# The last step of a hyperbolic-attention layer: a bank copy on another engine, and a value product earlier in the order

**Profiler page.** How to read it: one execution, slowest core, us unless ns; L and a number is a source line. 1 busy time by engine, 2 the same in 40 slices (tenths; PEclk the granted TensorE clock), 3 DMA queues, 4 the chain that set the end, 5 groups by cost and what they waited for, 6 DMA issues and landing times.

```text
span 730.6 us, 10666 instructions
## 1 busy us (share of the span) xinstructions
PE 600.3 (82%) x3530; PEld 350.7 (48%) x3565; DVE 598.9 (82%) x1146; ACT 622.0 (85%) x505; POOL 110.1 (15%) x94
## 2 busy tenths in 40 slices
PE   4755977788879887988888898978987988879997
PEld 2431354363626353645453545444554545366574
DVE  6889998989797969896989788988888797964152
ACT  2458897999999999999899989998989899885441
POOL 4016011204020301020111111121112110211000
PEclk9995567998979889988898979897889889889999
DMA  4027251303030302121021203030303020200000
GB/s 119 0 31 158 58 132 33 81 12 76 7 82 6 77 6 53 33 55 31 25 61 28 58 18 68 21 65 14 72 14 72 0 58 1 59 0 2 0 30 30
DMA packets 15867, 31.89 MB, mean 44 GB/s; under 512 B 2656, under 2 KB 8160, under 8 KB 13792
## 3 DMA queue, kind: packets, MB, share of 16 engines
q0 software_dynamic: 2304, 16.78, 11.3%
q1 hardware_dynamic: 12496, 14.18, 7.3%
q10 hardware_dynamic: 1040, 0.58, 0.4%
HBM read 9.50 MB, written 4.19 MB: 19 GB/s over the span
## 4 chain that ended last, share of the span: by engine, by line
PE 36%; ACT 30%; issue 17%; DVE 13%; DMA 1%; another core or an unknown queue 1%; ACTq 0%; DVEq 0%; SPq 0%
PE PS L1047 14%; ACT X L512 13%; ACT Z L513 8%; PE PS L1055 6%; PE PS L1030 5%; ACT PT L522 4%; DVE Z L763 3%; PE PS L1071 2%; DVE Z L777 2%; ACT L512 2%; PE PS L1033 2%; DVE Z L773 2%; PE PS L1121 2%; PE PS L1132 2%; PE PS L1082 1%
## 5 line engine op out<-in xcount | busy, mean ns | idle before, releaser
L763 DVE TENSOR_SCALAR_CACHE_REDUCE Z<-PS 128x512 f32<-128x512 f32 (+3 forms) x384 | 192.9, 554 | 46.2 <-PE PS L1030 26.1
L1047 PE MATMUL PS<-ident,Z 128*128 128x128 f32 x1152 | 190.3, 291 | 31.0 <-ACT PT L522 28.0
L522 ACT ACTIVATE PT<-PS 128x512 f32<-128x512 f32 x288 | 162.8, 601 | 37.6 <-PE PS L1055 23.5
L1047 PEld LDWEIGHTS PS<-ident,Z 128*128 128x128 f32 x1152 | 147.5, 151 | 56.2 <-ACT PT L522 34.0
L1030 PE MATMUL PS<-Ks,Qs 64*128 64x512 bf16 (+3 forms) x384 | 136.2, 398 | 31.5 <-DVE Z L763 25.9
L777 DVE TENSOR_TENSOR Z<-Z 128x4616 f32<-128x4616 f32 x32 | 160.2, 5007 | 1.1 <-ACT Z L502 1.1
L773 DVE TENSOR_TENSOR Z<-Z,X 128x2568 f32<-128x2568 f32 (+1 forms) x32 | 144.1, 4506 | 5.9 <-ACT Z L513 5.8
L1071 PE MATMUL PS<-PT,Vg 128*18 128x512 f32 (+7 forms) x768 | 113.6, 619 | 30.9 <-DVE yS L784 30.9
L502 ACT ACTIVATE Z<-Z 128x4616 f32<-128x4616 f32 x32 | 129.7, 4057 | 2.2 <-DMA Z<-X 2.2
L512 ACT ACTIVATE X<-Z 128x4616 f32<-128x4616 f32 (+1 forms) x32 | 127.1, 3973 | 1.4 <-DVE Z L767 1.2
L513 ACT ACTIVATE Z<-Z 128x4616 f32<-128x4616 f32 (+1 forms) x32 | 126.9, 3966 | 0.0
(11 more groups left out here) (171 smaller groups left out, 373.1 us busy)
## 6 DMA issues: line engine op xcount, KB each, us to landing
Z<-X POOLq DMA_DIRECT2D x16, 1024.0 KB, 7.5
Qs<-qk_parts SPq DMA_DIRECT2D x56, 48.0 KB
Ks<-qk_parts SPq DMA_DIRECT2D x56, 48.0 KB
qk_parts<-Z SPq DMA_DIRECT2D x6, 256.0 KB, 3.9
qk_parts<-PT SPq DMA_DIRECT2D x6, 256.0 KB, 4.2
xres<-in_L_attn_x SPq DMA_DIRECT2D x4, 256.0 KB, 6.3
out<-X SPq DMA_DIRECT2D x4, 256.0 KB, 2.3
Qs<-qk_parts SPq DMA_DIRECT2D x28, 32.0 KB
```

Of the source, the lines that this page charges most:

```text
L522: nc.scalar.activation(PT[:, u % 2, k, :], PS[:, T0 + k % NTB, :], ACT.Exp, scale=-SIGMA).then_inc(p_ready, 1)
L763: nc.vector.tensor_scalar(Z[:, u, own:own + w], PS[:, Z0 + i % NZB, 0:w], ONE_EPS, None, ALU.max, ALU.min, accum_out=Z[:, u, col:col + 1]) ...
L1047: mm(PS[:, bank, o:o + P], Z[:, u, OFF[t] + jt * P:OFF[t] + (jt + 1) * P], ident[:], is_transpose=True, start=(o == 0), stop=True, skip_gr ...
```

**Old kernel.**

| what | value |
| --- | --- |
| time, median of 3 (lowest to highest) | 729.59 us (729.47 to 737.71) |
| profiled execution, its span | 732.4 us, 730.6 us |
| PE, DVE, ACT busy | 600.3, 598.9, 622.0 us (82%, 82%, 85%) |
| L522, exponential of one bin (x288) | 601 ns each |
| L784, VectorE's copy of one PSUM bank (x32) | 683 ns each |
| L502, logarithm of one unit (x32) | 4,057 ns each |
| chain that ended last, by engine | PE 36%, ACT 30%, issue 17%, DVE 13% |

**Reference program.**

```python
q, k, v = split_heads(layernorm(x) @ W_qkv + b_qkv)
tq, sq = expmap0(q); tk, sk = expmap0(k)
neg_inner = tq tk^T - sq sk^T
dist = arccosh(max(neg_inner, 1 + 1e-7))
scores = where(causal, -dist ** 2 / sqrt(D), -inf)
attn = softmax(scores) * spike_mask
x = x + (attn @ v) @ W_out + b_out
h = silu(layernorm(x) @ wg^T) * (layernorm(x) @ wu^T)
x = x + h @ wd^T
```

**Change tried.** VectorE instead of ScalarE copies batch 0's transposed outputs, behind its second root sum of the last step. TensorE's product of the last group's unit 0 with the values goes from the middle of unit 2's bins (in `pe_end`) to the place behind `out_projection(0)`, ahead of unit 1's bins. The load of ScalarE's table of logarithm and exponential at the head of the closing part of `act_step` goes.

```diff
@@ act_step (ScalarE)
                 if not end:
                     roots(g, 2 * h)
                     roots(g, 2 * h + 1)
-                if last and not end:
-                    copy_yT(0)
-                nc.scalar.preload_act_table_set("natural_log_exp_and_others")
+                if not end:
+                    nc.scalar.preload_act_table_set("natural_log_exp_and_others")
                 if not begin:
                     exps(*prev(g, h)[0], 0, EXPS, first=first)
@@ (VectorE)
+            def copy_yT(b):
+                for n in range(2):
+                    dve.wait_ge(e_yT, 2 * b + n + 1)
+                    nc.vector.tensor_copy(yT[b][:, n * BANK:(n + 1) * BANK], PS[:, YT0[b] + n, :]).then_inc(e_yTc, 1)
+
@@ dve_step
                 if not end:
                     add_roots(g, 2 * h + 1)
+                if last and not end:
+                    copy_yT(0)
                 if h:
                     normalise(g - 1)
@@ pe_end
-                for k in range(NTB):
-                    transposed(G - 1, 2, k)
-                values(G - 1, 0)
-                for k in range(NTB, NB):
+                for k in range(NB):
                     transposed(G - 1, 2, k)
                 values(G - 1, 1)
@@ pe_step
                 if last:
                     out_projection(0)
+                    values(G - 1, 0)
                 for i in range(NP):
```

**Predicted.** ScalarE's exponentials and logarithms were taken to set the pace, with TensorE's bins behind them. The terms 2.6 + 2.8 + 3.9 = 9.3 us turn 729.6 into 720.3 us, with a range of 717.5 to 725.0.

**After the run.** Faster: a run takes 1.2% less time than it did.

The changed kernel took 723.89 us (median of 4, 723.43 to 724.02). The kernel before took 730.13 us beside it (median of 4, 729.47 to 737.71). The ratio is 0.9883, with a 95% interval from 0.9839 to 0.9928: faster, by less than 2%. The interval stands for about 5 to 12 us of 730 us and is that wide because the kernel before scatters.

A forecast was written before the change was run, and what follows sets the result against it.

The forecast's parts named there:

- The copy off ScalarE: Before unit 0's exponentials: without ScalarE's idling and copying its table load ends 3.3 us earlier, of which 2.6 us count.
- VectorE has slack for the copies: On VectorE: the copies cost about 1.4 us, before a normalisation and a square with slack.
- Unit 1's nine exponentials: On ScalarE: the value product fills TensorE's hole, the clock should hold, and 8.4 us become about 5.6: 2.8 us less.
- Unit 2's exponentials no longer wait for the product and the table load: On ScalarE, 661.30 to 665.45 us: both waits go, some 0.2 us are left, 3.9 us less.
- Everything behind unit 2 moves as a whole: From 665 us on: a fixed order of TensorE follows and should move as a whole.
- The rival, about 732 us: Clock falls anyway, product takes 5.5 us and holds unit 1's bins back, VectorE's later copies lose the lead: slower kernel.

**Why the prediction was right, and where a term was off.**

The main cause of the 9.78 us that the changed kernel saves from ScalarE's last root to its end is the new place of the value product. With the product alone put back, that stretch took 90.37 us instead of 85.25, 5.12 us more. The place acts in two ways: the clock holds, as the product fills a hole of TensorE (1.41 us of the 5.12, measured with dummy work in the hole), and the exponentials of the next unit no longer wait for the product (the other 3.71). The copy's move is the second cause: with the copy alone put back on ScalarE the stretch took 88.72 us, 3.47 us more, a part of which is a lag of TensorE told below. The rest is that TensorE's clock was low for longer in the one trace of the kernel before than in the run with the product put back: unit 1's nine exponentials took 8.39 and 7.11 us.

The prediction was 720.3 us, with 717.5 to 725.0 as its range; the kernel took 723.89 us, 6.2 us less than the 730.13 us of before beside it. Point by point:

- *The copy off ScalarE: 3.3 us at the table load, of which the bins behind TensorE's transposes give a part back, 2.6 us.* The way is right; the step that missed is the fixed size. From the root's end to unit 1's first exponential the two traces show 17.32 us (635.57 to 652.89) and 13.99 us (636.35 to 650.34), so 3.33 us were kept and nothing was given back. But TensorE began the transposes of batch 0's outputs 1.63 us behind the root's end in the trace of before and 0.06 us behind it in the changed kernel's. In the run with the product put back and dummies in the hole it began them 1.68 us behind, and there 0.55 us were given back between unit 0 and unit 1 (13.22 us against 12.68). So with a late TensorE in both kernels the term would be about 2.8 us (an estimate, 3.33 less 0.55), near the forecast. With a level one it would be about 1.8 us (an estimate, from the run with the copy put back: 87.03 us from the start of these transposes to the end, against 85.19). The prediction read the wait of 2.27 us from one trace and took it as given.
- *VectorE has slack for the copies.* Right: they took 1.28 us, and the square behind them still waited 0.71 us for ScalarE's logarithm, as long as before.
- *Unit 1's nine exponentials: 2.8 us, as the product fills TensorE's hole and the clock holds.* Right. They took 8.39 us before, with the granted clock at 0.50 of 2.4 GHz from 653 to 659 us, behind 3.15 us of standing. In the changed kernel TensorE was busy for 4.95 of the 5 us from 648 to 653 and the clock was 1.00, that is 2.4 GHz. That the hole was the cause is shown by a pair of runs: with the product put back the clock fell to 0.79 and 0.65 in two windows of 3 us and the nine took 7.11 us; with dummy transposes in the hole besides, it was 1.00 and they took 5.70 us. That is 2.69 us of 8.39 in the trace of before and 1.41 us in that pair. By the rule in the Trainium skill, page "TensorE: Matmul & The Clock Gate", section "What's actually happening", "the default state is throttled, and activity releases the throttle"; the dummies, which compute nothing of use, agree with it.
- *Unit 2's exponentials no longer wait for the product and the table load: 3.9 us.* Right, with 3.7 us: the wait was 4.17 us, and the eighteen exponentials now take 11.58 us, where nine of 5.70 and nine of 5.42 make 11.12, so 0.46 us are left, because a bin comes from TensorE every 0.65 us and an exponential takes 0.60. The load's part of it needs care. Before, it hid behind the product: with the product put back and without the load, the wait was 4.17 us all the same. Once the product is away the load would lie on the chain, and with it put back the stretch took 0.90 us more. Taking it out protects a part of the other gain.
- *Everything behind unit 2 moves as a whole.* Right: 59.83 us before, 59.79 us after.
- *The rival, about 732 us: the clock falls all the same, and VectorE's later copies eat the lead.* Neither came: the clock held, and from unit 0 to unit 1 it took 12.67 us before and 12.68 us after.

The terms by the traces are 3.3, 2.7 and 3.7 us, and their sum of 9.7 us agrees with the 9.78 us of the stretch. Like with like it is less: about 9.2 us with a late TensorE in both kernels (an estimate, 9.78 less 0.55), and 8.2 us from the start of the output transposes to the end (93.40 to 85.19 us). The medians differ by 6.2 us only, so the sum of 9.3 us was too large for them, and it is the width of the range that takes this up.

Two things on record point to a smaller gain than these two traces show. The profiled execution of the kernel before, 732.4 us, lies 2.3 us above its median, and that of the changed kernel, 723.43 us, 0.5 us below. And the low clock can be shorter: with TensorE level and a low clock as short as in the run with the product put back, the kernel before would need about 6.9 us more than the changed one (an estimate, 8.21 less 1.28). The interval of the ratio, about 5 to 12 us, holds all these numbers. That they explain the 6.2 us is argued and not shown: there is one trace of each of the two kernels.

**What to carry to other kernels.**

A hole in TensorE behind another engine's long instruction cost twice here: the bins behind it ran at a low clock, and work that could have stood in it stood in the way later. A piece of such work can be worth more in the hole than its own length: a product of 2.7 us gave 5.1 us. Judge a small change by the stretch from a common event to the end, since the whole time carries the scatter of everything ahead. Then look where the other engines stand at that event: counted from ScalarE's root the gain was 9.8 us, and counted from TensorE's transposes beside it 8.2 us.

**What was not expected of the hardware.**

The same hole of 3.15 us in TensorE, behind ScalarE's last logarithm, cost different amounts. In the trace of before the first bin behind it already ran at half speed (1.12 us for four transposes), and the granted clock was 0.50 from 653 to 659 us. With the product put back the first two bins behind the hole ran at full speed (0.65 and 0.60 us), the third took 1.06 us, and with the sixth (0.60 us) the speed was back, so that unit 1's exponentials took 7.11 us and not 8.39. Against the 5.70 us of unit 1's exponentials at full clock that is 1.41 and 2.69 us, so a price for a fall of the clock that is read from one trace can be off by nearly a factor of two. Why the same hole acted later in one trace than in the other is open.

Where ScalarE went straight from the root to the load, the load cost what its row says, and nothing besides. From the end of the last root to the first exponential, a change from the square root's set to that of logarithm and exponential, the changed kernel needed 1.31 us with a load of 1.28 us in it. The Trainium skill, page "ScalarE: Activation LUTs", section "What ACT_TABLE_LOAD costs", states 1,283 ns for the load, which agrees, and about 1,380 ns of drain besides for every switch to another set; here there is no room for that, and the measurement decides.
